# Residual laid by node under the transpose of Y, logits moved forward, seven strip groups

## The chip, the cores and the metric

The kernel runs on the 8 cores of one Trainium2 chip. Each core works on one graph of a batch of 8, with no traffic between cores. The metric is the device time of the slowest core in microseconds (us): 86.73 us for the kernel before, the median of 3 runs (86.58 to 87.03).

## The reference

For each graph: `x` is (2048, 64), `adj` is (2048, 2048), `U` is (2048, 16), all f32.

```python
Ws = 0.5 * (adj + adj.T)
K = Ws * sigmoid(U @ U.T)
d = rsqrt(maximum(K.sum(-1), 1e-12))
y = w_scale * (K * d[:, None] * d[None, :]) @ x
out = layernorm(x + y)          # over the 64 channels, eps 1e-5
```

K is symmetric, and a layernorm does not change when a node's row is scaled (if eps is scaled along). So the kernel computes K @ (d * x) + x / d for each node and normalises that.

## The kernel before

The 2048 nodes are 16 blocks of 128. Only the upper triangle of K is made from inputs: row t (128 nodes) for blocks j >= t. The host packs adj and its transpose side by side, and `CUTS` divides the rows into 32 chunks of 1 to 8 blocks, loaded in order by SyncE (L288 to L295) into 7 slots. VectorE adds the two halves of a chunk (L447) and multiplies the sum into K, where the sigmoid of the logits already lies, with the row's sum as a by-product (L459). The logits tiles (40, L566) and their sigmoids (ScalarE, L364) come ahead of that. The lower triangle comes from the upper one: a strip (L572) is up to four TensorE transposes of K blocks of one column j over the rows of one group (`ROWS_PER_GROUP`), and ScalarE copies it from its bank to K (L367), with its row sum. Six PSUM banks serve the quarters of U (L553), logits and strips in turn, so TensorE is at most six fills ahead of ScalarE.

When all of row t is there, VectorE sums its parts to a degree (L469, L471; `DEGREE_LAG` says how many steps of adds and multiplies later), GpSimd makes r = degree^-0.5 (L333) and Z[t] = r * XW[t] (L335), where XW is x * w_scale (L325), and TensorE accumulates the products of Z[t] and K[t] (L580) into Y, two banks ("parts" 0 and 1 of 8 blocks each), with channels in the partitions. Each tile t has 8 product records, four for each part. x / r (XR) is made by ScalarE for rows 0 to 11 (L373) and by VectorE for the last four (L503), and is added to Y by matmuls with an identity (L594), a pair of rows at a time.

At the end, part by part: ScalarE copies Y to YT (L393), TensorE turns it to nodes in the partitions with a matrix that also subtracts the mean over channels (L605, `centre`), ScalarE squares (L397, L400), VectorE sums (L510) and makes the variance (L516), ScalarE the root (L405), VectorE its reciprocal (L522), and both scale the result (L411, L527), which SyncE stores (L306). ScalarE's order at the end is: take out part 0, take out part 1, squares 0, root 0, normalise 0, squares 1, root 1, normalise 1.

TensorE's order is written out in `ORDER`: u is a quarter of U, l logits tiles, s strips, p a tile's products (p11.0 is one part of it), x a residual pair, k the turn of a part. An engine works strictly in its order; ScalarE empties banks in the order of the fills.

Of the kernel before, what the change touches and what calls it, by code (L numbers as in the profile page):

```python
# [62 lines left out]
def adjacency_resnorm_kernel(nc, x, both, U, w_scale, out):  # L63
# [95 lines left out]
    with ctx:  # L159
# [263 lines left out]
        def _(dve):  # L423
            dve.memset(left[UR:P, :].bitcast(f32), 0.0).then_inc(left_zeroed, 1)
            dve.memset(centre[:, :], 0.0).then_inc(centre_made, 1)
            dve.wait_ge(centre_made, 1)
            for h in range(2):
                dve.memset(centre[C * h:C * (h + 1), C * h:C * (h + 1)], -1.0 / C).then_inc(centre_made, 1)
            dve.wait_ge(ident_made, 2)
            dve.wait_ge(centre_made, 3)  # L430
            dve.tensor_tensor(centre[:, :], centre[:, :], ident[:, :], ALU.add).then_inc(centre_made, 1)
# [109 lines left out]
        def _(pe):  # L541
# [42 lines left out]

            def residual(n):

                if 2 * n < ACT_ROWS:
                    pe.wait_ge(act_divided, 2 * n + 2)
                else:
                    pe.wait_ge(dve_divided, 1)  # L590
                k = next(k for k, (a, b) in enumerate(PARTS) if a <= 2 * n < b)
                at = n - PARTS[k][0] // 2
                for h in range(2):
                    pe.matmul(Y[C * h:C * (h + 1), k, at, :], XR[:, 2 * n + h, :], ident[:, :], start=False, stop=False)  # L594

            def turn(i):
                pe.wait_ge(centre_made, 4)
                pe.wait_ge(yt_copied, i + 1)
# [51 lines left out]
```

## Time and profile before

| | before |
|---|---|
| median of 3 runs | 86.73 us |
| profiled execution | 87.45 us |
| its span, slowest core (3) | 85.3 us |
| spans of the 8 cores | 83.5 to 85.3 us |
| TensorE matmul busy | 64.4 us (76%), 352 records |
| VectorE busy | 57.8 us (68%) |
| ScalarE busy | 52.3 us (61%) |
| GpSimd busy | 27.9 us (33%) |
| HBM read | 18.48 MB |
| chain of waits | DMA 36%, TensorE 36%, VectorE 13% |

The span runs from the first to the last instruction; 2.15 us of the profiled execution lie outside it. Busy shares are averages over stages with different limits, so the stretches below are read one at a time. The ends of matmuls are modelled, and a group of records that follow each other can show an end 0.1 to 0.2 us after the next group's start; the work of TensorE is therefore counted from start to start.

### The profile page before, as it was taken

To read this page: it belongs to the slowest core of one execution; us is meant where nothing else is said; L and a number is where in the kernel's file an instruction comes from. 1 tells how busy PE (TensorE), PEld (TensorE's weight loads), DVE (VectorE), ACT (ScalarE), POOL (GpSimd) and SP (SyncE) were. 2 spreads that over 40 slices of the span, in tenths; PEclk is the share of its full clock that TensorE was granted. 3 is DMA by queue.
4 is the path that set the end of the run, shared out by engine and by line. 5 is a ranking of instruction groups with operands and counts; after the bars stand their busy time and mean duration, and the time that the engine had idled before them with its cause. 6 is when DMAs were issued, how large, how long until landed. Compare 5 with 4: busy or idle time off the path is not lost.

```text
span 85.3 us, 1264 instructions; the slowest of 8 cores (83.5 to 85.3 us)
## 1 busy us (share of the span) xinstructions
PE 64.4 (76%) x352; PEld 36.1 (42%) x352; DVE 57.8 (68%) x147; ACT 52.3 (61%) x159; POOL 27.9 (33%) x47
## 2 busy tenths in 40 slices
PE   0058945101999999999996999999999999996200
PEld 0037722002863269828341399443383344363100
DVE  4780569959879987749997899979999313001660
ACT  6353999500898889999990279940469191116640
POOL 6600080007280091522609018255468332000000
PEclk9999997555589999999999999999999999999975
DMA  1888999999999999999999999997570000000033
GB/s 25 158 198 271 279 348 348 305 327 351 303 343 360 343 326 309 338 326 349 319 277 331 351 347 308 309 301 192 164 164 22 0 8 4 0 0 0 0 123 123
DMA packets 5334, 19.08 MB, mean 224 GB/s; under 512 B 720, under 2 KB 1360, under 8 KB 5072
## 3 DMA queue, kind: packets, MB, share of 16 engines
q1 hardware_dynamic: 5328, 19.01, 70.1%
q8 instruction: 3, 0.05, 0.3%
q14 instruction: 3, 0.02, 0.1%
HBM read 18.48 MB, written 0.52 MB: 223 GB/s over the span
## 4 chain that ended last, share of the span: by engine, by line
DMA 36%; PE 36%; DVE 13%; SPq 4%; issue 3%; ACT 3%; POOL 2%; DVEq 0%
DMA S<-both 36%; PE Y L580 23%; PE BANKS L572 9%; DVE S L447 5%; DVE K L459 3%; SPq L293 2%; PE Y L594 2%; DVE sq_sum L510 1%; POOL r L333 1%; PE BANKS L605 1%; POOL Z L335 1%; ACT S L397 1%; ACT S L393 1%; SPq L301 1%; PE BANKS L566 1%
## 5 line engine op out<-in xcount | busy, mean ns | idle before, releaser
L580 PE MATMUL Y<-K,Z 128*64 128x512 f32 x128 | 30.6, 601 | 0.8 <-POOL Z L335 0.8
L447 DVE TENSOR_TENSOR S<-S 128x512 f32<-128x512 f32 (+7 forms) x32 | 23.3, 727 | 7.0 <-DMA S<-both 6.9
L459 DVE CUSTOM_DVE_ANT_0 K<-K,S 128x512 f32<-128x512 f32 (+7 forms) x32 | 24.7, 773 | 3.5 <-ACT K L364 1.8
L367 ACT ACTIVATE K<-BANKS 128x512 f32<-128x512 f32 (+3 forms) x37 | 19.1, 555 | 12.7 <-PE BANKS L572 12.7
L333 POOL TENSOR_TENSOR r<-deg_c,minus_half 128x1 f32<-128x1 f32 (+1 forms) x15 | 14.0, 930 | 33.6 <-DVE deg_c L471 33.6
L572 PE MATMUL BANKS<-ident,K 128*128 128x128 f32 x120 | 16.9, 282 | 6.6 <-DVE deg_parts L459 5.6
L364 ACT ACTIVATE K<-BANKS 128x512 f32<-128x512 f32 (+3 forms) x40 | 18.9, 558 | 4.1 <-PE BANKS L566 4.1
L572 PEld LDWEIGHTS BANKS<-ident,K 128*128 128x128 f32 x120 | 13.4, 142 | 12.2 <-issue 8.9
L566 PE MATMUL BANKS<-right,left 128*128 128x512 f32 (+3 forms) x40 | 14.9, 470 | 2.1 <-ACT right L360 1.1
L580 PEld LDWEIGHTS Y<-K,Z 128*64 128x64 f32 x128 | 8.1, 136 | 13.2 <-issue 10.1
L566 PEld LDWEIGHTS BANKS<-right,left 128*128 128x128 f32 x40 | 8.3, 230 | 6.6 <-ACT K L364 3.0
L367 ACT ACTIVATION_READ_ACCUMULATOR K<-BANKS 128x1 f32 x37 | 8.9, 244 | 0.0
L335 POOL TENSOR_TENSOR Z<-XW,r 128x64 f32<-128x64 f32 (+1 forms) x15 | 7.9, 524 | 1.2
L553 PE MATMUL BANKS<-ident,K 128*128 128x128 f32 x16 | 4.0, 416 | 4.8 <-DVE K L438 4.8
L510 DVE TENSOR_REDUCE sq_sum<-S 128x6 f32<-128x384 f32 x2 | 1.1, 552 | 7.7 <-ACT S L397 7.7
L553 PEld LDWEIGHTS BANKS<-ident,K 128*128 128x128 f32 x16 | 3.2, 220 | 5.1 <-issue 5.1
L373 ACT ACTIVATE XR<-X,r_inverse 128x64 f32<-128x64 f32 x12 | 3.7, 392 | 2.2 <-POOL r_inverse L342 2.2
L393 ACT ACTIVATE S<-Y 128x512 f32<-128x512 f32 x2 | 1.2, 598 | 6.3 <-PE Y L580 6.3
L325 POOL TENSOR_TENSOR XW<-X,ws 128x1024 f32<-128x1024 f32 x1 | 1.9, 1893 | 7.3 <-DMA X<-x 7.3
L469 DVE TENSOR_REDUCE deg<-deg_parts 128x1 f32<-128x9 f32 (+1 forms) x15 | 2.3, 156 | 2.6 <-ACT K L367 2.5
L594 PEld LDWEIGHTS Y<-ident,XR 128*64 128x64 f32 x32 | 2.1, 136 | 4.2 <-issue 3.8
L594 PE MATMUL Y<-ident,XR 128*64 128x128 f32 x32 | 3.2, 279 | 0.0
(41 smaller groups left out, 34.3 us busy)
## 6 DMA issues: line engine op xcount, KB each, us to landing
S<-both SPq DMA_DIRECT2D x5, 768.0 KB, 16.6
S<-both SPq DMA_DIRECT2D x5, 640.0 KB, 14.7
S<-both SPq DMA_DIRECT2D x6, 512.0 KB, 10.9
S<-both SPq DMA_DIRECT2D x3, 896.0 KB, 14.6
S<-both SPq DMA_DIRECT2D x2, 1024.0 KB, 16.0
S<-both SPq DMA_DIRECT2D x5, 256.0 KB, 6.2
S<-both SPq DMA_DIRECT2D x2, 384.0 KB, 9.4
X<-x SPq DMA_DIRECT2D x1, 512.0 KB, 8.6
```

Source lines behind the costliest of these rows:

```text
L333: pool.tensor_tensor(r[:, own], deg_c[:, own], minus_half.broadcast_to([P, t1 - t0]), ALU.pow).then_inc(r_made, 1)
L335: pool.tensor_tensor(Z[:, own, :], XW[:, own, :], by_node(r, t0, t1), ALU.mult).then_inc(z_made, t1 - t0)
L364: act.activation(K[:, t, blocks(j0, j1)], bank(i)[:, blocks(0, j1 - j0)], ACT.Sigmoid).then_inc(bank_emptied, 1)
L367: act.activation(K[:, j, blocks(a, b)], bank(i)[:, blocks(0, b - a)], ACT.Copy, accum_out=deg_parts[:, j, MOST_PIECES + g:MOST_PIECES + g ...
L373: act.activation(XR[:, t, :], X[:, t, :], ACT.Copy, scale=r_inverse[:, t:t + 1]).then_inc(act_divided, 1)
L447: dve.tensor_tensor(S[:, c % NS, 0:w], S[:, c % NS, 0:w], S[:, c % NS, w:2 * w], ALU.add).then_inc(dve_added, 1)
L459: dve.tensor_tensor_reduce(out=own, in0=own, in1=S[:, c % NS, 0:P * (j1 - j0)], scale=1.0, scalar=0.0, op0=ALU.mult, op1=ALU.add, accum_ou ...
L553: last = pe.transpose(bank(i)[:, blocks(n, n + 1)], M[:, QB * q + n, :], ident[:, :])
L566: pe.matmul(bank(i)[:, blocks(0, j1 - j0)], left[:, blocks(t, t + 1)], right[:, blocks(j0, j1)], start=True, stop=True).then_inc(bank_fill ...
L572: last = pe.transpose(bank(i)[:, blocks(n, n + 1)], K[:, t, blocks(j, j + 1)], ident[:, :])
L580: last = pe.matmul(Y[C * h:C * (h + 1), k, 0:n1 - n0, :], Z[:, t, :], columns[:, h, n0:n1, :], start=(t == 0), stop=(t == T - 1))
L594: pe.matmul(Y[C * h:C * (h + 1), k, at, :], XR[:, 2 * n + h, :], ident[:, :], start=False, stop=False)
```

## The change

x is centred over its channels ahead of everything: VectorE sums it in two pieces of 8 blocks, GpSimd divides by 64 and subtracts. K @ (r * x) of a centred x has a mean of zero over channels, so the matrix `centre` goes, and the turn becomes a plain transpose. w_scale moves into the copy of Y to YT, as the scale of that activation, and XW goes. The residual x / r goes into the same banks that the turn writes, as one matmul with the identity standing and XR moving per bank, by node, and the transposes of YT are added onto it. `ORDER` brings 34 logits tiles ahead of the first product instead of 20; the strip groups are 4, 4, 3, 2, 1, 1, 1 rows (40 strips, before 37, still 120 blocks); the chunks are 30 instead of 32; degrees come at other steps; ScalarE squares part 0 before it takes out part 1.

```diff
-ROWS_PER_GROUP = (4, 4, 4, 2, 1, 1)
+ROWS_PER_GROUP = (4, 4, 3, 2, 1, 1, 1)
-CUTS = ((7, 12), (9,), (10,), (10,), (10,), (11,), (11,), (12,), (12,), (13,), (12,), (14,), (14,), (14,), (15,), ())
+CUTS = ((1, 8), (9,), (8,), (9,), (11,), (11,), (11,), (11,), (11,), (12,), (13,), (12,), (), (14,), (), ())
-X_AFTER = 0
+X_PIECES = ((0, 8), (8, 16))
+X_AFTER = (0, 0)
+X_SUMS_AFTER = (0, 1)
+X_CENTRED_AFTER = (0, 1)
-u0 l1 u1 u2 l1 u3 l4 s1 l2 s1 l12 p0 l3 p1 l2 x1
-l1 s1 l2 s1 l1 s4 l1 s4 p2 s1 l1 s1 l4 s2 p3 l2
-x1 s1 p4 p5 x1 l1 s1 l1 s4 l1 s5 p6 p7 x1 p8 s2
-p9 s5 p10 p11.0 p11.1 s3 p12.1 x1 p12.0 x1 p13.1 p13.0 x1 p14.0 p15.0 p14.1
-x1 k0 p15.1 k1
+u0 l1 u1 u2 u3 l20 s1 l6 s1 l7 p0 l1 p1 s1 l1 s4
+l1 s1 l2 s6 l1 s2 p2 p3 p4 s1 p5 s3 p6 s5 p7 s3
+p8 s5 p9 p10 s2 p11.0 p11.1 s5 p12.0 p12.1 p13.1 p13.0 p14.0 p15.0 g0 k0
+p14.1 p15.1 g1 k1
-DEGREE_LAG = (1, 0, 1, 1, 0, 1, 3, 1, 1, 0, 2, 2, 1, 1, 3, 0)
+DEGREE_LAG = (1, 2, 1, 1, 1, 1, 1, 1, 1, 1, 1, 1, 3, 1, 1, 2)
...
         def fills_before_divide(n):
-            scaled_at = min(i for i, (kind, what) in enumerate(PE_ORDER) if kind == "products" and what[1] == 2 * n + 1)
-            return max(fills_until(scaled_at), fills_until(PE_ORDER.index(("residual", n))) - DIVIDE_AHEAD)
+            return fills_until(min(i for i, (kind, what) in enumerate(PE_ORDER) if kind == "products" and what[1] == 2 * n + 1))
...
-            pool.tensor_tensor(XW[:, :, :].rearrange("p t c -> p (t c)"), X[:, :, :].rearrange("p t c -> p (t c)"),
-                               ws.broadcast_to([P, T * C]), ALU.mult).then_inc(xw_made, 1)
+            def centre_piece(n):
...
+                pool.wait_ge(x_summed, n + 1)
+                pool.tensor_scalar(x_mean[:, own], x_sum[:, own], 1.0 / C, None, ALU.mult).then_inc(x_scaled, 1)
+                pool.wait_ge(x_scaled, n + 1)
+                pool.tensor_tensor(X[:, own, :], X[:, own, :], by_node(x_mean, t0, t1), ALU.subtract).then_inc(x_centred, 1)
...
-                act.activation(YT[:, t0 // 2:t1 // 2, :], Y[:, i, 0:(t1 - t0) // 2, :], ACT.Copy).then_inc(yt_copied, 1)
+                act.activation(YT[:, t0 // 2:t1 // 2, :], Y[:, i, 0:(t1 - t0) // 2, :], ACT.Copy, scale=ws[:, 0:1]).then_inc(yt_copied, 1)
...
             take_out(0)
+            squares(0)
             take_out(1)
-            squares(0)
             root(0)
...
                 multiply(c)
+                for n in range(len(X_PIECES)):
+                    if c == X_SUMS_AFTER[n]:
+                        own = slice(*X_PIECES[n])
+                        dve.wait_ge(x_loaded[n], 16)
+                        dve.tensor_reduce(x_sum[:, own], X[:, own, :], AX.X, ALU.add).then_inc(x_summed, 1)
...
-            def residual(n):
+            def residual(i):
...
+                t0, t1 = PARTS[i]
+                m = t0 + ACT_TILES[i]
+                pe.matmul(bank(NF + 2 * i)[:, 0:C * (m - t0)], ident[:, :], XR[:, t0:m, :], start=True, stop=False)
+                pe.matmul(bank(NF + 2 * i + 1)[:, 0:C * (t1 - m)], ident[:, :], XR[:, m:t1, :], start=True, stop=False)
...
-                    last = pe.matmul(to, YT[:, n, :], centre[:, :], start=True, stop=True)
+                    last = pe.matmul(to, YT[:, n, :], ident[:, :], start=False, stop=n in (m - 1, n1 - 1), is_transpose=True)
```

## Rows read from the trace of the kernel before

**Rows 1.** Windows of 5 us: busy us (count) by engine, PE clock, DMA share, GB/s

```profile
10.00:15.00 5.00, 2.89 (x11) 1.68 (x9) 3.43 (x4) 4.80 (x12) 1.89 (x1) 0.89 0.99 328
15.00:20.00 5.00, 0.34 (x1) 0.00 (x0) 3.78 (x9) 1.03 (x2) 0.30 (x1) 0.50 0.99 323
20.00:25.00 5.00, 4.10 (x14) 3.41 (x14) 4.39 (x8) 3.40 (x10) 3.29 (x4) 0.59 0.98 327
...
45.00:50.00 5.00, 4.24 (x24) 1.67 (x21) 4.00 (x9) 1.00 (x4) 2.04 (x3) 1.00 0.97 346
...
65.00:70.00 5.00, 5.00 (x31) 2.02 (x29) 2.08 (x15) 3.23 (x15) 1.84 (x5) 1.00 0.01 3
```

**Rows 2.** TensorE's timeline: start us, us, line, operation, count, [idle before, its releaser]

```profile
25.21 1.94 PE L580 MATMUL Y<-K,Z 128*64 128x512 f32 x8
...
36.47 1.94 PE L580 MATMUL Y<-K,Z 128*64 128x512 f32 x8
...
47.02 1.94 PE L580 MATMUL Y<-K,Z 128*64 128x512 f32 x8 [0.76 <-POOL Z L335]
...
53.77 3.65 PE L580 MATMUL Y<-K,Z 128*64 128x512 f32 x16
...
62.01 2.07 PE L572 MATMUL BANKS<-ident,K 128*128 128x128 f32 x17
64.01 3.65 PE L580 MATMUL Y<-K,Z 128*64 128x512 f32 x16
```

**Rows 3.** ScalarE's timeline, the same columns

```profile
14.95 1.09 ACT L364 ACTIVATE K<-BANKS 128x512 f32<-128x512 f32 x2
21.60 0.38 ACT L367 ACTIVATE K<-BANKS 128x256 f32<-128x256 f32 x1 [5.57 <-PE BANKS L572]
...
21.97 5.33 ACT L364 ACTIVATE K<-BANKS 128x256 f32<-128x256 f32 x12
...
35.09 0.64 ACT L367 ACTIVATE K<-BANKS 128x512 f32<-128x512 f32 x1
...
35.66 0.65 ACT L367 ACTIVATE K<-BANKS 128x512 f32<-128x512 f32 x1
...
79.49 0.21 ACT L405 ACTIVATE std<-var 128x8 f32<-128x8 f32 x1 [0.56 <-DVE var L516]
...
80.38 0.49 ACT L397 ACTIVATE S<-BANKS 128x384 f32<-128x384 f32 x1
```

**Rows 4.** VectorE's timeline, the same columns

```profile
46.96 0.83 DVE L459 CUSTOM_DVE_ANT_0 K<-K,S 128x640 f32<-128x640 f32 x1
...
48.01 0.82 DVE L447 TENSOR_TENSOR S<-S 128x640 f32<-128x640 f32 x1 [0.20 <-DMA S<-both]
...
50.44 0.15 DVE L469 TENSOR_REDUCE deg<-deg_parts 128x1 f32<-128x9 f32 x1
...
66.47 0.29 DVE L459 CUSTOM_DVE_ANT_0 K<-K,S 128x128 f32<-128x128 f32 x1
```

**Rows 5.** GpSimd's timeline, the same columns

```profile
51.92 0.29 POOL L335 TENSOR_TENSOR Z<-XW,r 128x64 f32<-128x64 f32 x1
```

**Rows 6.** The chain of waits in order of time: start us, us, what

```profile
72.39 0.22 PE Y L594 x4
...
75.40 1.09 PE BANKS L605 x8
76.48 1.03 PE Y L580 x4
...
77.54 0.60 ACT S L393
```

**Rows 7.** Groups by line and shape: count, busy us, mean ns, idle before

```profile
L605 PEld LDWEIGHTS BANKS<-centre,S 128*128 128x128 f32 x16 | 1.9, 191 | 1.8 <-issue 1.8
...
L411 ACT ACTIVATE S<-BANKS,rstd 128x64 f32<-128x64 f32 x4 | 1.0, 311 | 0.5 <-DVE rstd L522 0.5
...
L400 ACT ACTIVATE S<-BANKS 128x64 f32<-128x64 f32 x4 | 0.9, 236 | 0.0
```

More of the change, by code:

```diff
@@ L48 @@
 ACT_ROWS = 12
-DIVIDE_AHEAD = 3
 def chunks_of(T):
@@ L96, in adjacency_resnorm_kernel @@
     PE_ORDER = []
-    tiles_left, strips_left, pairs_left = iter(TILES), iter(STRIPS), iter(range(T // 2))
+    tiles_left, strips_left = iter(TILES), iter(STRIPS)
     for word in ORDER.split():
@@ L105, in adjacency_resnorm_kernel @@
             PE_ORDER += [("strip", next(strips_left)) for _ in range(int(number))]
-        elif kind == "x":
-            PE_ORDER += [("residual", next(pairs_left)) for _ in range(int(number))]
+        elif kind == "g":
+            PE_ORDER.append(("residual", int(number)))
         elif kind == "k":
@@ L114, in adjacency_resnorm_kernel @@
             PE_ORDER += [("products", (k, int(number))) for k in range(NPARTS)]
-    assert next(tiles_left, None) is None and next(strips_left, None) is None and next(pairs_left, None) is None
+    assert next(tiles_left, None) is None and next(strips_left, None) is None
     products_order = [what for kind, what in PE_ORDER if kind == "products"]
@@ L187, in adjacency_resnorm_kernel @@
         ident = sb("ident", [P, P])
-        centre = sb("centre", [P, P])
-        XW = sb("XW", [P, T, C])
+        x_sum = sb("x_sum", [P, T])
+        x_mean = sb("x_mean", [P, T])
         XR = sb("XR", [P, T, C])
@@ L242, in adjacency_resnorm_kernel @@
         ws_loaded = sem("ws_loaded")
-        x_loaded = sem("x_loaded")
+        x_loaded = [sem(f"x_loaded{n}") for n in range(len(X_PIECES))]
+        x_summed = sem("x_summed")
+        x_scaled = sem("x_scaled")
+        x_centred = sem("x_centred")
         ident_made = sem("ident_made")
@@ L259, in adjacency_resnorm_kernel @@
         z_made = sem("z_made")
-        xw_made = sem("xw_made")
         inverse_made = sem("inverse_made")
@@ L298, in _ @@
                 load_chunk(c)
-                if c == X_AFTER:
+                if c == X_AFTER[0]:
                     sp.dma_start(ws[:, :], w_scale.broadcast_to([P, 1])).then_inc(ws_loaded, 16)
-                    sp.dma_start(X[:, :, :], x[:, :, :]).then_inc(x_loaded, 16)
+                for n, (t0, t1) in enumerate(X_PIECES):
+                    if c == X_AFTER[n]:
+                        sp.dma_start(X[:, t0:t1, :], x[:, t0:t1, :]).then_inc(x_loaded[n], 16)
             for i in range(NPARTS):
@@ L321, in _ @@
             pool.wait_ge(const_made, CONSTS)
-            pool.wait_ge(ws_loaded, 16)
-            pool.wait_ge(x_loaded, 16)
-            pool.tensor_tensor(XW[:, :, :].rearrange("p t c -> p (t c)"), X[:, :, :].rearrange("p t c -> p (t c)"),
-                               ws.broadcast_to([P, T * C]), ALU.mult).then_inc(xw_made, 1)
-            pool.wait_ge(xw_made, 1)
+            def centre_piece(n):
+                t0, t1 = X_PIECES[n]
+                own = slice(t0, t1)
+                pool.wait_ge(x_summed, n + 1)
+                pool.tensor_scalar(x_mean[:, own], x_sum[:, own], 1.0 / C, None, ALU.mult).then_inc(x_scaled, 1)
+                pool.wait_ge(x_scaled, n + 1)
+                pool.tensor_tensor(X[:, own, :], X[:, own, :], by_node(x_mean, t0, t1), ALU.subtract).then_inc(x_centred, 1)
             def scale_rows(b):
@@ L334, in scale_rows @@
                 pool.wait_ge(r_made, b + 1)
-                pool.tensor_tensor(Z[:, own, :], XW[:, own, :], by_node(r, t0, t1), ALU.mult).then_inc(z_made, t1 - t0)
+                pool.wait_ge(x_centred, 1 + min(n for n, piece in enumerate(X_PIECES) if t1 <= piece[1]))
+                pool.tensor_tensor(Z[:, own, :], X[:, own, :], by_node(r, t0, t1), ALU.mult).then_inc(z_made, t1 - t0)
             for b in range(len(BATCH)):
+                for n in range(len(X_PIECES)):
+                    if BATCH[b][0] == X_CENTRED_AFTER[n]:
+                        centre_piece(n)
                 scale_rows(b)
@@ L411, in normalise @@
                     act.activation(OUT[:, t, :], act_turned(i)[:, n, :], ACT.Copy, scale=rstd[:, t:t + 1]).then_inc(act_normed, 1)
+            act.wait_ge(ws_loaded, 16)
             take_out(0)
+            squares(0)
             take_out(1)
-            squares(0)
             root(0)
@@ L424, in _ @@
             dve.memset(left[UR:P, :].bitcast(f32), 0.0).then_inc(left_zeroed, 1)
[L425 to L431, printed above, removed]
             dve.wait_ge(u_loaded, 16)
@@ L493, in _ @@
                 multiply(c)
+                for n in range(len(X_PIECES)):
+                    if c == X_SUMS_AFTER[n]:
+                        own = slice(*X_PIECES[n])
+                        dve.wait_ge(x_loaded[n], 16)
+                        dve.tensor_reduce(x_sum[:, own], X[:, own, :], AX.X, ALU.add).then_inc(x_summed, 1)
                 done = degrees_due(c + 2 if AHEAD_FROM <= c < NCH - 1 else c + 1, c + 1, done)
@@ L583, in products, with turn @@
                     last.then_inc(product_done, 1)
-            def residual(n):
[L587 to L598, printed above, removed]
+            def residual(i):
                 bank_free(NF + 2 * i)
                 bank_free(NF + 2 * i + 1)
+                if PARTS[i][0] < ACT_ROWS:
+                    pe.wait_ge(act_divided, min(PARTS[i][1], ACT_ROWS))
+                if PARTS[i][1] > ACT_ROWS:
+                    pe.wait_ge(dve_divided, 1)
+                t0, t1 = PARTS[i]
+                m = t0 + ACT_TILES[i]
+                pe.matmul(bank(NF + 2 * i)[:, 0:C * (m - t0)], ident[:, :], XR[:, t0:m, :], start=True, stop=False)
+                pe.matmul(bank(NF + 2 * i + 1)[:, 0:C * (t1 - m)], ident[:, :], XR[:, m:t1, :], start=True, stop=False)
+            def turn(i):
+                pe.wait_ge(yt_copied, i + 1)
                 n0, n1 = (n // 2 for n in PARTS[i])
```

1 line of the change is left out of this document (removed).

## The prediction, made before the change was run

> **What bounds the kernel now.** I read the windows first. TensorE is busy in all of every 5 us window from 25 to 75 us, as from 65 to 70, except from 45 to 50, where it is 4.24 [rows 1]; from 15 to 20 it does 0.34 us of work and ScalarE 1.03 [rows 1]. So there are four sections. Up to the first product at 25.21 [rows 2] the inputs are the limit (DMA share 0.99 [rows 1]), and TensorE and ScalarE sit idle. From p2 at 36.47 to p6 at 53.77 TensorE is nearly full, but Z still arrives only just in time: p5 waits 0.76 us for it [rows 2]. From p6 to the end of p15.1, at 76.48 + 1.03 = 77.5 [rows 6], TensorE alone is the limit; I call that end T. From T on the chain runs over ScalarE and VectorE to the span's end at 85.3, 7.8 us. In it squares 1 on ScalarE start at 80.38 [rows 3], T + 2.9; from there to the end it is 4.9 us.
>
> **Logits forward.** ScalarE stops at 14.95 + 1.09 = 16.04 and goes on at 21.60, after 5.57 us [rows 3]: TensorE stands at its second strip, which waits for row 1, and the logits behind it wait too. The new order puts 14 more tiles (6144 columns) ahead of p0. 12 sigmoids of together 5376 columns took 5.33 us [rows 3], 0.99 ns for a column, so these take 6.1 us, against 5.57 idle: p0 starts at 25.2 to 25.8, hardly later. Up to p2 the new order has 10 logits tiles (3584 columns, 3.55 us) and 4 strips more than the old one. Strips leave ScalarE every 35.66 - 35.09 = 0.57 us [rows 3], so 2.3 us. That is 5.85 us against the same 5.57, and p2 comes at 36.5 to 37.5 instead of 36.47; I take 37.0. Nothing is gained by then, but 10 tiles and 4 strips have left the stretch behind.
>
> **From p2 to p6.** The old order takes 53.77 - 36.47 = 17.3 us [rows 2]. The new one holds p2 to p5 and four strips with 12 blocks. A tile takes half of two tiles' 3.65 us, 1.8 [rows 2]; 17 blocks of strips take 64.01 - 62.01 = 2.0 us, 0.118 each [rows 2]. So 7.2 + 1.4 and four changes of kind, 9.0 us, and p6 could start at 46. It can't. Z of tile 5 lets p5 go at 47.02 [rows 2], and it comes from inputs whose bytes and order are as before. So TensorE waits there for about 2.5 us, in the place of the work that left; behind it stand the strips, and ScalarE, which would copy them, is idle too. Then p6 needs Z of tile 6, now at 51.92 + 0.29 = 52.2 [rows 5]. This one moves: tile 6's last multiply ends at 46.96 + 0.83 = 47.8, but its degree comes three steps later, at 50.44 [rows 4]. With a lag of 1 it comes behind the next add, at 48.01 + 0.82 = 48.8 [rows 4], 1.6 us sooner: Z6 at 50.6. p5 from 47.0 and three strips (11 blocks; two of them need row 7's first chunk, which is added from 48.01 and multiplied as long again, to 49.7) end by 50.5. So p6 starts at 50.6, 3.2 us earlier. Ends: 49.5, if row 7's first chunk, now 4 blocks and not 5, lands sooner, and 53, if p5 and the strips run at half rate (below). I take 50.6, from the rows of just these chunks.
>
> **From p6 to T.** Old: 77.5 - 53.77 = 23.7 us. The strips left for this stretch grow from 27 to 52 blocks: 25 x 0.118 = +2.95. Five residual pairs leave, 0.22 each [rows 6]: -1.1. The turn of part 0 took 1.09 for 8 records [rows 6]; as 4 transposes it takes 4 x 0.118 + 0.1 = 0.55: -0.5. New is g0: two matmuls, 4 records, 1024 columns. It lies under the copy of part 0, which the turn now waits for with no product between: 0.60 [rows 6] + 0.1 = +0.7. A record of 512 columns takes 1.8 / 8 = 0.225, so g0 takes 0.45 if only its columns count, and 0.45 + 4 weight loads of 0.19 [rows 7] = 1.2 if every load shows. A record of the old turn took 1.09 / 8 = 0.14 for 128 columns, 0.08 above its columns, so I take 0.45 + 4 x 0.08 = 0.8, about covered. Sum 25.8, T = 50.6 + 25.8 = 76.4: 1.1 us earlier.
> The Trainium skill, "TensorE: Matmul & The Clock Gate", Part 2, says that the engine pulls a weight load ahead of running matmuls, so that it is hidden; by that g0 takes 0.45 and T stays at 76.4, as the copy is longer. The turn's 0.14 for a record [rows 6] does not agree.
>
> **Does the rest keep pace?** VectorE's multiplies end at 66.47 + 0.29 = 66.8 [rows 4]. It has two chunks less and two sums of x more. An add of 640 columns takes 0.82 [rows 4], so a sum of 512 takes 0.7 at most; both lie before 16 us, where VectorE is busy 3.43 of 5 us [rows 1] and waits for inputs. That cover gone, they would cost 1.4. GpSimd's centring takes the place of XW's product of the same size in the same stretch. TensorE must wait if the last Z is late: p6 at 50.6 and 17.4 us of work put the last five strips at 67.2 to 68.0, five short copies at 0.37 each (21.60 to 21.97 [rows 3]) end at 69.4, and degree, r and Z take 52.2 - 50.44 = 1.8 [rows 4, 5]: 71.2. p14 is due at 71.6. That is 0.4 us of slack, so T can't win much more than 1.5.
>
> **The tail.** Squares 0 now run while TensorE does p14.1 and p15.1, 1.8 us, and are over at T. Then part 1 is copied: 0.60 [rows 6], and a scale from memory costs at most 0.311 - 0.236 = 0.08 more (a copy of 64 columns with one, a square without [rows 7]). From root 0 to squares 1 it took 80.38 - 79.49 = 0.9 [rows 3]. So squares 1 can start at T + 1.6. g1 takes to T + 0.8 and the turn 0.55, T + 1.4: covered. T + 1.6 instead of T + 2.9: 1.3 us. Ends: 0.9, if g1 takes 1.2, and 1.4.
>
> **The granted clock.** It was at 2.4 GHz up to some point between 10 and 15 us, where TensorE did 2.89 us of work (mean 0.89), at 1.2 GHz through the idle stretch and 0.59 from 20 to 25 [rows 1]. It did not fall through the 0.76 us wait at 47 [rows 1, 2]. The new wait for Z5 is three times that. At half rate p5 and the strips behind it lose up to 1.8 + 1.4 us, of which p6's own wait for Z6 hides some. Ends 0 and 2.5 on T; I take 0.4, nearer to nothing, because the loss is over as soon as Z6 is late enough.
> The Trainium skill, same page, "HAM oscillation", says that a kernel that waits between its bursts of matmuls begins each burst throttled. By that the 2.5 us wait gives back part of what the moved logits win. Rows 1 agree for the idle stretch before 21 us; no row has a wait of 2.5 us in the dense part.
>
> **Sum**, against the profiled execution: -1.1 + 0.4 - 1.3 = -2.0, 87.45 - 2.0 = 85.45 us. That execution lies 0.7 above the median of the runs; from there 86.73 - 2.0 = **84.7 us**.
>
> **Rivals.** A: the middle wins more. p6 starts at 49.5, the clock stays, T comes 2.0 earlier, and the tail gives 1.4: 83.3. For it: rows 4 have the chunk that p6 waits for. Against: the 0.4 us of slack at p14. B: the middle wins nothing, because Z5 or Z6 comes later than I read it, or the longer strips behind p7 and p8 wait for multiplies; the tail alone is left, 86.73 - 1.3 = 85.4, and 86.6 where T is 1.2 later. For it: VectorE's end at 66.8 hardly moves. C, slower: the clock falls in the wait for Z5 and stays at 1.2 GHz through p5, its strips, p6 and the strips behind it, as it stayed from before 15 to after 20 us [rows 1]. That is 1.8 + 1.4 + 1.8 + 2.4 = 7.4 us of work, done in twice the time. Without any loss the time would be 84.3; half of 7.4 gives 88.0, and from a loss of 2.9 on the change is slower. Against: dense work from 25 us on had the full clock again. D: the logits don't fill the idle 5.57 us, and p2 slips by 2 us; the slip goes into the wait for Z5, and the time is the forecast's.
>
> **Chances.** Forecast with D, 84.0 to 85.3: 0.47; A 0.15; B 0.23; C 0.10; anything else, near no change, 0.05. About 0.5% (86.3 to 87.2) can't be told from no change. Faster: 0.47 + 0.15 + 0.16 of B = 0.78; same 0.07 + 0.05 = 0.12; slower 0.10. The range of 8 in 10 leaves out C, the upper end of B and half of A's spread: 83.3 to 86.5.
>
> **What would show it.** ScalarE busy between 16 and 21.6; p2 near 37; a wait of 2 us or more for Z ahead of p5, and the clock there; p6 3 us earlier; 25.8 us from p6 to T; squares 1 at T + 1.6. The prediction is wrong if Z5 moves away from 47, if the clock stays down, or if T does not come earlier.

## The result and the profile after

| | before | changed |
|---|---|---|
| median of 4 runs | 86.88 us (86.58 to 87.39) | 85.83 us (85.79 to 85.90) |
| profiled execution, span of its slowest core | 87.45, 85.3 (core 3) | 85.79, 83.9 (core 5) |
| ratio to before, 95% interval | | 0.9874 [0.9824, 0.9924] |
| ratio to before on another chip (f1 below) | | 0.997 [0.9939, 1.0001] |

The change is faster, by 1.05 us, where 2.0 was forecast; on the second chip it was not clearly faster at all. 85.83 lies inside the range of 83.3 to 86.5 and 1.1 above the predicted point. The ratios are of fast executions alone; the profiled one of f4 below is a slow one, more than 1.5% above the fastest of its kernel.

The windows of the changed kernel on core 5 (busy us and count of PE, PEld, DVE, ACT, POOL; PE clock, DMA share, GB/s), to be held against [rows 1]:

```profile
15.00:20.00 5.00, 4.71 (x13) 2.08 (x12) 3.76 (x5) 5.00 (x12) 0.00 (x0) 1.00 0.99 304
20.00:25.00 5.00, 4.68 (x16) 2.98 (x17) 3.85 (x5) 5.00 (x16) 3.86 (x4) 0.66 1.01 332
25.00:30.00 5.00, 1.69 (x9) 0.45 (x5) 4.62 (x9) 1.54 (x5) 2.29 (x2) 1.00 1.01 350
30.00:35.00 5.00, 4.59 (x17) 2.01 (x18) 4.44 (x10) 1.10 (x5) 3.16 (x4) 0.66 1.00 332
```

ScalarE's idle stretch before 21 us is filled, as forecast (5.00 instead of 1.03). But a new hole stands from 25 to 30: TensorE does 1.69 us of work there, and ScalarE 1.54. TensorE's timeline of core 5 shows what it waits for, and the rest of the way to the tail (columns as in [rows 2]):

```profile
24.50 1.94 PE L588 MATMUL Y<-K,Z 128*64 128x512 f32 x8
26.36 0.33 PE L574 MATMUL BANKS<-right,left 128*128 128x128 f32 x1
30.41 3.21 PE L588 MATMUL Y<-K,Z 128*64 128x512 f32 x8 [3.72 <-POOL Z L342]
33.55 0.90 PE L580 MATMUL BANKS<-ident,K 128*128 128x128 f32 x3
...
41.63 5.37 PE L588 MATMUL Y<-K,Z 128*64 128x512 f32 x24
46.94 0.44 PE L580 MATMUL BANKS<-ident,K 128*128 128x128 f32 x2
47.30 1.94 PE L588 MATMUL Y<-K,Z 128*64 128x512 f32 x8
...
50.83 1.94 PE L588 MATMUL Y<-K,Z 128*64 128x512 f32 x8
52.70 2.40 PE L580 MATMUL BANKS<-ident,K 128*128 128x128 f32 x20
55.03 1.94 PE L588 MATMUL Y<-K,Z 128*64 128x512 f32 x8
...
73.62 0.49 PE L603 MATMUL BANKS<-XR,ident 128*128 128x128 f32 x2
```

p1 waits 3.72 us for Z of tile 1 and then runs mostly at 1.2 GHz (granted clock 0.58 in this stretch): 33.55 - 30.41 = 3.1 us to the next start, where p0 took 26.36 - 24.50 = 1.9. p2 follows at 41.6 on this core, and p5 finds its Z there: the wait that I had forecast at 47 us is gone on cores 5 and 1, because TensorE is late. On the other six it is there, 0.49 to 1.71 us long, at full clock. Core 0:

```profile
45.68 1.94 PE L588 MATMUL Y<-K,Z 128*64 128x512 f32 x8 [1.71 <-POOL Z L342]
```

VectorE and GpSimd say why Z1 is late (the first fence is VectorE, the second GpSimd, both on core 5):

```profile
12.96 1.09 DVE L462 CUSTOM_DVE_ANT_0 K<-K,S 128x896 f32<-128x896 f32 x1
...
22.36 1.09 DVE L450 TENSOR_TENSOR S<-S 128x896 f32<-128x896 f32 x1 [0.99 <-DMA S<-both]
23.60 1.71 DVE L462 CUSTOM_DVE_ANT_0 K<-K,S 128x896 f32<-128x896 f32 x1
...
27.21 0.16 DVE L472 TENSOR_REDUCE deg<-deg_parts 128x1 f32<-128x10 f32 x1
```

```profile
10.14 1.04 POOL L333 TENSOR_TENSOR X<-X,x_mean 128x512 f32<-128x512 f32 x1
...
22.57 1.79 POOL L333 TENSOR_TENSOR X<-X,x_mean 128x512 f32<-128x512 f32 x1
27.64 1.64 POOL L339 TENSOR_TENSOR r<-deg_c,minus_half 128x1 f32<-128x1 f32 x1 [3.28 <-DVE deg_c L474]
29.35 1.01 POOL L342 TENSOR_TENSOR Z<-X,r 128x64 f32<-128x64 f32 x1
```

Row 1's last multiply is over at 25.3, and its degree comes only at 27.21, behind the next add and multiply: `DEGREE_LAG` of tile 1 went from 0 to 2. The multiply itself took 1.71 us, where the same shape took 1.09 at 12.96; it began while GpSimd subtracted the mean from the second piece of x. That subtraction in turn began during VectorE's add and took 1.79, where the first piece, with VectorE waiting for inputs, took 1.04. GpSimd was free again at 24.4 and waited 3.28 us for the degree, so the subtraction delays Z1 only through the multiply. Core 0 shows the same two times, 1.71 and 1.72; on cores 1 and 6, where the multiply began 0.04 us before the subtraction, the multiply took 1.09 and the subtraction 1.95.

The tail on ScalarE, and the end of the chain of waits (start us, us, what), both on core 5:

```profile
77.13 0.69 ACT L403 ACTIVATE S<-Y,ws 128x512 f32<-128x512 f32 x1 [0.98 <-PE Y L588]
...
78.62 0.49 ACT L407 ACTIVATE S<-BANKS 128x384 f32<-128x384 f32 x1
```

```profile
73.69 0.42 PE BANKS L603 x2
74.11 0.65 PE BANKS L604 x2
74.75 0.46 PE BANKS L612 x4
...
79.14 0.56 DVE sq_sum L518
79.76 0.41 issue
80.37 0.22 ACT std L415
```

Squares 1 start 78.62 - 77.13 = 1.49 us behind T, where before it was 2.84 (80.38 in [rows 3], the copy at 77.54 in [rows 6]). But a pause of 0.41 us that waits for nothing stands between the sum of part 1 and its variance.

To compare kernels I read six points on all eight cores: the starts of p1, p2, p5 and p6; T, here the start of ScalarE's copy of part 1; and the end. Medians over the cores of each profiled execution, in us, with the ratio of times to the kernel before on the same chip:

| kernel | p1 | p2 | p5 | p6 | T | T - p6 | end - T | ratio, 95% |
|---|---|---|---|---|---|---|---|---|
| before | 27.3 | 35.9 | 45.7 | 52.7 | 76.3 | 23.6 | 7.9 | 1 |
| changed | 28.6 | 38.2 | 45.8 | 49.3 | 75.7 | 26.3 | 7.0 | 0.9874 [0.9824, 0.9924] |
| e1_swap_only | 27.3 | 36.0 | 45.6 | 52.1 | 75.8 | 23.6 | 6.8 | 0.9882 [0.9836, 0.9928] |
| e2_no_swap | 28.5 | 39.2 | 46.2 | 49.8 | 76.1 | 26.3 | 8.2 | 1.0101 [1.0067, 1.0135] |
| e3_degree1_early | 26.4 | 38.1 | 45.9 | 49.8 | 76.3 | 26.6 | 6.9 | 0.99 [0.9849, 0.9952] |
| e4_degree6_late | 28.2 | 38.1 | 45.5 | 50.9 | 77.2 | 26.3 | 6.8 | 1.0113 [1.0043, 1.0183] |
| e5_no_residual | 28.4 | 39.5 | 45.6 | 49.5 | 76.7 | 26.6 | 6.8 | 0.9935 [0.9893, 0.9978] |
| e6_dve_pad | 28.7 | 39.1 | 46.2 | 49.7 | 76.3 | 26.6 | 6.4 | 0.9941 [0.9905, 0.9977] |
| e7_logits_only | 27.0 | 35.0 | 44.9 | 52.0 | 75.7 | 23.7 | 8.0 | 0.9952 [0.9914, 0.9991] |
| e8_degrees_at_once | 26.8 | 38.2 | 45.3 | 49.9 | 76.6 | 26.5 | 6.8 | 0.9974 [0.9929, 1.0018] |
| f1_changed_kernel | 28.7 | 39.0 | 45.6 | 49.5 | 75.8 | 26.4 | 6.8 | 0.997 [0.9939, 1.0001] |
| f2_swap_and_logits | 27.1 | 34.5 | 44.4 | 51.3 | 75.1 | 23.7 | 7.0 | 0.9839 [0.9792, 0.9886] |
| f3_degree1_and_pad | 26.6 | 38.1 | 45.9 | 49.5 | 76.6 | 26.5 | 6.4 | 0.9952 [0.9912, 0.9992] |
| f4_old_strip_groups | 28.5 | 38.8 | 45.9 | 49.6 | 80.0 | 30.6 | 6.8 | 1.0449 [1.0388, 1.0509] |

p6 comes 3.4 us earlier, T - p6 is 2.7 longer, and of the middle 0.6 is left at T (0.4 on the slowest core, 77.54 to 77.13). But each row is a single execution, and that of the kernel before lay high: e1, whose middle is the old one, has T 0.5 earlier too. So a difference of some 0.5 us in T is not shown by this table.

The spans of all cores in all the executions behind the ratios say more. The median core took 83.7 us in the kernel before (mean of 19 executions on the chip of f1), 83.1 in f1 (12) and 82.3 in f2 (6). Less end - T from the table, T is at 75.8, 76.3 and 75.3 us, an estimate from these rows; for e2 on its own chip it is 76.3 against 75.8 before. By this the changed kernel's T is not earlier than the old one but some 0.5 us later on f1's chip. On the chip of the table above, its 1.05 us are little more than the 0.9 by which end - T fell. So its gain is the tail's.

### The profile page after: what moved, and what is told of

It is laid out like the page before. It is cut to its first block, busy times and chain, and to the rows that moved or that the text cites. A ratio compares the mean times of both kernels' runs of the same rounds, so it can differ in the third digit from the quotient of the medians.

```text
span 83.9 us, 1212 instructions; the slowest of 8 cores (81.3 to 83.9 us)
## 1 busy us (share of the span) xinstructions
PE 68.5 (82%) x320; PEld 35.2 (42%) x320; DVE 57.4 (68%) x139; ACT 52.6 (63%) x165; POOL 31.1 (37%) x50
## 4 chain that ended last, share of the span: by engine, by line
PE 31%; issue 28%; POOL 22%; DMA 8%; DVE 3%; ACT 2%; SPq 2%; POOLq 0%; DVEq 0%
PE Y L588 22%; POOL r L339 11%; DMA X<-x 8%; PE BANKS L580 8%; POOL Z L342 5%; POOL X L333 3%; POOL r_inverse L352 1%; DVE x_sum L501 1%; ACT S L403 1%; PE BANKS L604 1%; DVE sq_sum L518 1%; DVE S L535 1%; SPq L302 1%; ACT S L421 1%; POOL x_mean L331 1%
## 5 line engine op out<-in xcount | busy, mean ns | idle before, releaser
L588 PE MATMUL Y<-K,Z 128*64 128x512 f32 x128 | 31.2, 622 | 3.8 <-POOL Z L342 3.7
L450 DVE TENSOR_TENSOR S<-S 128x640 f32<-128x640 f32 (+7 forms) x30 | 23.0, 768 | 6.4 <-DMA S<-both 6.3
L339 POOL TENSOR_TENSOR r<-deg_c,minus_half 128x1 f32<-128x1 f32 (+1 forms) x15 | 15.3, 1019 | 31.6 <-DVE deg_c L474 31.6
L462 DVE CUSTOM_DVE_ANT_0 K<-K,S 128x640 f32<-128x640 f32 (+7 forms) x30 | 23.6, 790 | 3.1 <-ACT K L374 1.5
L574 PE MATMUL BANKS<-right,left 128*128 128x512 f32 (+3 forms) x40 | 16.8, 489 | 1.8 <-DVE right L444 1.0
L342 POOL TENSOR_TENSOR Z<-X,r 128x64 f32<-128x64 f32 (+1 forms) x15 | 7.7, 515 | 1.2
L472 DVE TENSOR_REDUCE deg<-deg_parts 128x1 f32<-128x10 f32 (+1 forms) x15 | 2.3, 156 | 3.4 <-ACT K L377 3.4
L403 ACT ACTIVATE S<-Y,ws 128x512 f32<-128x512 f32 x2 | 1.4, 687 | 3.8 <-PE Y L588 3.8
L371 ACT ACTIVATE left<-BANKS 64x512 fp32r<-64x512 f32 x4 | 2.4, 590 | 1.0 <-PE BANKS L561 0.9
L333 POOL TENSOR_TENSOR X<-X,x_mean 128x512 f32<-128x512 f32 x2 | 2.8, 1416 | 0.2
```

The lines of the kernel that those rows point to most:

```text
L333: pool.tensor_tensor(X[:, own, :], X[:, own, :], by_node(x_mean, t0, t1), ALU.subtract).then_inc(x_centred, 1)
L339: pool.tensor_tensor(r[:, own], deg_c[:, own], minus_half.broadcast_to([P, t1 - t0]), ALU.pow).then_inc(r_made, 1)
L342: pool.tensor_tensor(Z[:, own, :], X[:, own, :], by_node(r, t0, t1), ALU.mult).then_inc(z_made, t1 - t0)
L450: dve.tensor_tensor(S[:, c % NS, 0:w], S[:, c % NS, 0:w], S[:, c % NS, w:2 * w], ALU.add).then_inc(dve_added, 1)
L462: dve.tensor_tensor_reduce(out=own, in0=own, in1=S[:, c % NS, 0:P * (j1 - j0)], scale=1.0, scalar=0.0, op0=ALU.mult, op1=ALU.add, accum_ou ...
L574: pe.matmul(bank(i)[:, blocks(0, j1 - j0)], left[:, blocks(t, t + 1)], right[:, blocks(j0, j1)], start=True, stop=True).then_inc(bank_fill ...
```

## The experiments

My theory after the result: the gain is the tail's, and what the middle wins ahead of p6 is lost behind it. Rivals: the late p1 costs the middle its gain; Z6, not TensorE, sets p6; the residual matmuls or the pause in the tail eat what was won. The kernels ran in three groups, e1 to e4, e5 to e8 and f1 to f4, each on one chip beside the kernel before. The changed kernel itself ran beside f2 to f4 only (as f1); its variants e2 to e6 and e8 can be held against it only across chips, and between two chips its own ratio went from 0.9874 to 0.997.

**The tail alone** (e1), and the change without it (e2, the same two lines swapped back):

```diff
             take_out(0)
+            squares(0)
             take_out(1)
-            squares(0)
```

> The kernel before, with one change: ScalarE squares part 0 before it takes out part 1. Theory 1 (the tail carries most of the gain): squares 0 take 0.9 us and fit between the turn of part 0 (ends at 76.4) and T at 77.5, so squares 1 move from T + 2.8 to about T + 1.9, where the old turn of part 1 ends. 0.9 to 1.0 us faster, ratio to before 0.988 to 0.990. Theory 2 (the gain comes from the middle, logits and strips): the squares delay the copy of part 1 and the swap alone gives nothing, ratio 0.998 to 1.002.

> The changed kernel with ScalarE's old order at the end (take out 0, take out 1, squares 0). Theory 1 (the tail carries most of the gain): squares 1 go back to T + 2.8, 1.2 to 1.3 us slower than the changed kernel, ratio to before 1.000 to 1.003. Theory 2 (the middle carries it): less than 0.3 us slower than the changed kernel, ratio about 0.988 to 0.991.

One line of the kernel before, moved, gives 0.9882, about as much as the whole change. ScalarE of e1:

```profile
77.17 0.60 ACT L393 ACTIVATE S<-Y 128x512 f32<-128x512 f32 x1
...
79.04 0.49 ACT L397 ACTIVATE S<-BANKS 128x384 f32<-128x384 f32 x1 [0.38 <-PE BANKS L605]
```

Squares 1 come 1.87 us behind T here and wait 0.38 for the old turn; in the changed kernel the shorter turn and the residual are over by then (1.49). All the rest of the change, without the swap, is slower than the kernel before on the same chip: 1.0101, more than the 1.003 that theory 1 allowed.

**The late p1** (e3):

```diff
-DEGREE_LAG = (1, 2, 1, 1, 1, 1, 1, 1, 1, 1, 1, 1, 3, 1, 1, 2)
+DEGREE_LAG = (1, 0, 1, 1, 1, 1, 1, 1, 1, 1, 1, 1, 3, 1, 1, 2)
```

> The changed kernel with the degree of tile 1 at once (lag 0, as before) instead of two steps later. Both theories: Z of tile 1 comes about 2 us sooner and the wait at p1 shrinks from 1 to 4 us to under 1.5. Theory 1 (all slips up to p4 go into the wait for Z of tile 5): p2 1 to 2 us earlier, p5 and the end where they were, ratio to before within 0.003 of the changed kernel's. Theory 2 (the late p1 and the half clock behind it cost time at the end): 0.5 us or more faster than the changed kernel.

p1 starts 2.2 us earlier in the median of the cores, p2 at the same time (1 to 2 us earlier was expected), and T is not earlier. TensorE of e3, core 7:

```profile
26.59 1.94 PE L588 MATMUL Y<-K,Z 128*64 128x512 f32 x8
...
31.58 3.48 PE L580 MATMUL BANKS<-ident,K 128*128 128x128 f32 x16 [2.35 <-DVE deg_parts L462]
...
46.28 1.94 PE L588 MATMUL Y<-K,Z 128*64 128x512 f32 x8 [0.98 <-POOL Z L342]
```

The wait moved on: to the strips that need row 3's last multiply (2.35 us, and a granted clock of 0.53 behind it), and to p5. So the p1 wait isn't what the change lost; it is one of several places where TensorE waits for the inputs.

**Is it Z6 that sets p6, and p6 that sets T?** Tile 6's degree three steps late again, as before the change (e4), and the degrees of tiles 1, 4, 5 and 6 with no lag at all (e8):

```diff
-DEGREE_LAG = (1, 2, 1, 1, 1, 1, 1, 1, 1, 1, 1, 1, 3, 1, 1, 2)
+DEGREE_LAG = (1, 2, 1, 1, 1, 1, 3, 1, 1, 1, 1, 1, 3, 1, 1, 2)
```

```diff
-DEGREE_LAG = (1, 2, 1, 1, 1, 1, 1, 1, 1, 1, 1, 1, 3, 1, 1, 2)
+DEGREE_LAG = (1, 0, 1, 1, 0, 0, 0, 1, 1, 1, 1, 1, 3, 1, 1, 2)
```

> The changed kernel with the degree of tile 6 three steps behind its last multiply, as before, instead of one. Theory 1 (Z of tile 6 sets p6, and TensorE is full from p6 to T): p6 1.5 us later, T and the time 1.0 to 1.6 us later, ratio to before 0.998 to 1.006. Theory 2 (the last Z, from VectorE's end, sets T): p6 later, T and the time the same as the changed kernel within 0.4 us, ratio 0.986 to 0.992.

> The changed kernel with the degrees of tiles 1, 4, 5 and 6 at once behind their last multiply, where they came one or two steps later. Theory 1 (Z of tiles 5 and 6 set p5 and p6, and T follows p6 by 26.3 us): p6 0.4 to 0.9 us earlier and the time too, ratio to before 0.977 to 0.984. Theory 2 (VectorE's end and the last Z set T): p6 earlier, T and the time within 0.3 us of the changed kernel's, ratio 0.984 to 0.991.

In e4 p6 waits 1.4 to 2.2 us for Z6 on seven of the eight cores, comes 1.6 later, and T is 1.5 later: T follows p6 by 26.3 in both. So the lag of 1 was worth what it was forecast to be. No lag at all gives nothing more: p6 is not earlier, and 0.9974 is what neither theory allowed. TensorE of e8, core 0:

```profile
46.88 1.94 PE L588 MATMUL Y<-K,Z 128*64 128x512 f32 x8 [1.59 <-POOL Z L342]
48.75 0.55 PE L580 MATMUL BANKS<-ident,K 128*128 128x128 f32 x3
50.46 1.06 PE L580 MATMUL BANKS<-ident,K 128*128 128x128 f32 x8 [1.16 <-DVE deg_parts L462]
51.45 1.94 PE L588 MATMUL Y<-K,Z 128*64 128x512 f32 x8
```

Now p5 waits for its Z, and the strips ahead of p6 wait for row 7's first chunk (1.16 us). With Z6 out of the way the next wait for inputs takes its place. In the changed kernel Z6 is ready 0.05 to 0.54 us ahead of p6 on the eight cores, so Z6 and TensorE's own strips are done nearly together.

**The residual** (e5): the two g0 and the two g1 matmuls left out, so the residual x / r is missing from what is computed, and the transposes start their banks afresh.

```diff
-                pe.matmul(bank(NF + 2 * i)[:, 0:C * (m - t0)], ident[:, :], XR[:, t0:m, :], start=True, stop=False)
-                pe.matmul(bank(NF + 2 * i + 1)[:, 0:C * (t1 - m)], ident[:, :], XR[:, m:t1, :], start=True, stop=False)
```

> The changed kernel without the four matmuls that lay x / r into the banks; the residual is left out of the result, all else runs as it did. Theory 1 (the residual lies under the copies of Y and shows only by what it exceeds them, 0.97 against about 0.8 us): T 0.2 to 0.3 us earlier, part 1's turn covered by ScalarE anyway, the time 0.1 to 0.4 us shorter than the changed kernel's. Theory 2 (its 1.9 us lie on the path): 1 us or more shorter.

TensorE of e5, core 6:

```profile
75.09 0.63 PE L610 MATMUL BANKS<-ident,S 128*128 128x128 f32 x4 [0.96 <-ACT S L403]
75.65 1.94 PE L588 MATMUL Y<-K,Z 128*64 128x512 f32 x8
78.47 0.63 PE L610 MATMUL BANKS<-ident,S 128*128 128x128 f32 x4 [0.88 <-ACT S L403]
```

The turns wait 0.96 and 0.88 us for the copies instead. From the turn's start to p14.1 it takes 75.65 - 75.09 = 0.56, so with the wait 1.52 us lie between the products, as much as the changed kernel has with the residual (75.14 - 73.62). T - p6 is 26.36 us on three cores and never shorter, 26.30 with the residual. So on TensorE's path the residual costs nothing; the 0.2 to 0.3 us that theory 1 expected at T did not come. The ratio, 0.9935, says nothing of it: e6 on the same chip has 0.9941 with the residual, but without the pause of 0.37 us that the next experiment takes away.

**The pause in the tail** (e6): eight memsets of one column at the head of VectorE's stream, which move all its later instructions by eight places. Their scratch tile is declared ahead of the small tiles of the tail, among them the sums and the variance, so these can lie elsewhere in SBUF too.

```diff
+            for n in range(8):
+                dve.memset(pad[:, n:n + 1], 0.0)
```

> The changed kernel with eight one-column VectorE memsets of a scratch tile at its very start, under the first load. The variance of part 1 starts 0.47 us behind its sum in the changed kernel and 0.1 behind it before. Theory 1 (the gap comes from where the instruction stands in VectorE's stream): with eight instructions more ahead, the gap at that variance falls back to 0.1 and 0.3 to 0.4 us are won, or it moves to another place. Theory 2 (the variance waits for ScalarE's accumulated sums): the gap stays at 0.47, the time is the changed kernel's within 0.2 us.

VectorE of e6, core 6:

```profile
79.20 0.55 DVE L521 TENSOR_REDUCE sq_sum<-S 128x6 f32<-128x384 f32 x1 [0.41 <-ACT S L408]
79.86 0.17 DVE L527 SCALAR_TENSOR_TENSOR var<-sq_sum,eps_deg 128x8 f32<-128x8 f32 x1
```

The variance starts 0.66 us behind the start of the sum; in the changed kernel it was 80.17 - 79.14 = 1.03. So these memsets take 0.37 us away, on all eight cores, and end - T falls to 6.4. Theory 2 is out. That it is the place in the stream, and not the place of the tiles, was not separated, and what the engine does in the pause no row shows.

**The logits alone** (e7), in the kernel before; strips, groups and degrees as they were:

```diff
-u0 l1 u1 u2 l1 u3 l4 s1 l2 s1 l12 p0 l3 p1 l2 x1
-l1 s1 l2 s1 l1 s4 l1 s4 p2 s1 l1 s1 l4 s2 p3 l2
-x1 s1 p4 p5 x1 l1 s1 l1 s4 l1 s5 p6 p7 x1 p8 s2
+u0 l1 u1 u2 u3 l20 s1 l6 s1 l7 p0 l1 p1 x1
+l1 s1 l1 s1 s4 l1 s4 p2 s1 l1 s1 l1 s2 p3
+x1 s1 p4 p5 x1 s1 s4 s5 p6 p7 x1 p8 s2
```

> The kernel before, with the logits moved forward as in the change and all else in its old order (strips, groups, residual, degrees, tail). Theory 1 (p6 comes from inputs: the strips ahead of it need row 7, Z of tile 6 its late degree): ScalarE's idle stretch is filled, TensorE waits ahead of p5 or the strips behind it, p6 at most 0.4 us earlier, ratio to before 0.994 to 1.002. Theory 2 (TensorE's total work sets the time): 2 us or more earlier, ratio 0.977 or less.

p2, p5, p6 and T all come 0.6 to 0.9 us earlier than in the one execution of before, and nothing behind p6 grows: 0.9952. Held against e1, which has the old middle, p6 and T of this execution are the same within 0.1; over all executions the median core's span is 0.4 us shorter than before on this chip (83.65 to 83.24), so the gain at T is some 0.5 us (an estimate, with end - T of 7.9 and 8.0). TensorE of e7, core 0:

```profile
44.76 3.24 PE L580 MATMUL Y<-K,Z 128*64 128x512 f32 x8 [2.15 <-POOL Z L335]
47.78 0.65 PE L594 MATMUL Y<-ident,XR 128*64 128x128 f32 x4
48.35 4.28 PE L572 MATMUL BANKS<-ident,K 128*128 128x128 f32 x36
```

Here is the forecast's wait for Z5 and the half clock behind it, on p5 (47.78 - 44.76 = 3.0 instead of 1.8, granted clock 0.58), on another tile than in the changed kernel. p6 and T are not later for it.

**Both good edits in the kernel before** (f2), beside the changed kernel (f1) on the same chip; f3 is the changed kernel with e3's and e6's edits; f4 is the changed kernel with the old groups:

```diff
-ROWS_PER_GROUP = (4, 4, 3, 2, 1, 1, 1)
+ROWS_PER_GROUP = (4, 4, 4, 2, 1, 1)
-p8 s5 p9 p10 s2 p11.0 p11.1 s5 p12.0 p12.1 p13.1 p13.0 p14.0 p15.0 g0 k0
+p8 s6 p9 p10 p11.0 p11.1 s3 p12.0 p12.1 p13.1 p13.0 p14.0 p15.0 g0 k0
```

> The changed kernel itself, as the measure for the three that follow. Both theories: 0.987 to 0.992 of the kernel before, end of the products (T) at 75.7 in the median of the cores, 26.3 us behind the start of p6, and 7.0 us from T to the end.

> The kernel before with two edits: the 14 logits tiles forward, and squares of part 0 ahead of the copy of part 1 on ScalarE. Centring, residual, chunks, strip groups and degrees stay as they were. Theory 'the tail pays, and only part of the logits' gain arrives': the two single gains add up, T 0.5 us earlier and T to end 1.1 shorter, 85.1 to 85.4 us, ratio 0.982 to 0.986, which is better than the whole change. Rival 'the parts need each other': the whole change is at least as good, ratio 0.988 or more here.

> The changed kernel with the degree of tile 1 two steps earlier and eight one-column memsets at the head of VectorE's stream. Theory 'p1 is covered by the wait for Z of tile 5, and the pause ahead of the variance is a matter of the place in the stream': p1 and p2 earlier by some 2 us and 0.1 us, T as in the changed kernel within 0.3, the pause ahead of the variance of part 1 is 0.1 us and not 0.47, T to end 6.5; ratio 0.3 to 0.5% below the changed kernel's. Rival 'p1 counts': T 0.7 us earlier or more and ratio 1% or more below.

> The changed kernel with the old strip groups of 4, 4, 4, 2, 1 and 1 rows: 37 strips instead of 40, the same 120 blocks; six strips of rows 8 to 11 behind p8, three behind p11. Theory 'the stretch from p6 to T is TensorE's own work': blocks are the same, so p6 to T stays at 26.3 within 0.3 and the time within 0.5% of the changed kernel's. Rival 'the seven groups make the strips available earlier and keep p11 to p15 from waiting': p6 to T longer by 0.5 us or more, with idle time ahead of p11 to p13 or of the strips behind them.

f2 took 85.05 us against 86.28 for f1 and 86.67 before: 0.9839, the best of all, 0.9839 / 0.997 = 0.987 of the changed kernel. f3 has no pause (end - T 6.4), and 0.9952 [0.9912, 0.9992], within the intervals of f1: the early p1 gives nothing at T here either (76.6 against 75.8). f4 took 90.68 us, 1.0449 [1.0388, 1.0509], and p6 to T is 30.6 us instead of 26.4: the rival has the direction, but the idle time lies ahead of p9 and not of p11 to p13. TensorE of f4, core 1:

```profile
57.94 0.52 PE L580 MATMUL BANKS<-ident,K 128*128 128x128 f32 x3 [0.49 <-DVE deg_parts L462]
61.17 2.81 PE L580 MATMUL BANKS<-ident,K 128*128 128x128 f32 x17 [2.70 <-DVE deg_parts L462]
63.90 6.24 PE L588 MATMUL Y<-K,Z 128*64 128x512 f32 x24
```

Six strips stand ahead of p9 here, five of rows 8 to 11 and one of row 12. With a group of four rows they want row 11's multiplies, 2.70 us late; behind them p9 starts at 63.9, where the cores of f1 have it at 59.5 to 62.5. The kernel before, with the same groups, does p9 ahead of all six. So the third group of three rows is what lets strips of rows 8 to 10 stand ahead of p9; f4 says nothing of what the groups are worth with the strips behind p9.

TensorE from 25 to 50 and from 50 to 75 us, on the slowest core each (columns as in the windows above): the kernel before, the changed kernel, f2.

```profile
25.00:50.00 25.00, 24.24 (x139) 12.81 (x138) 20.57 (x42) 19.79 (x60) 8.51 (x12) 1.00 0.99 332
```

```profile
25.00:50.00 25.00, 21.06 (x114) 10.81 (x111) 22.02 (x48) 13.36 (x47) 12.33 (x15) 0.93 1.00 335
50.00:75.00 25.00, 24.89 (x139) 11.64 (x137) 16.81 (x61) 14.29 (x55) 10.89 (x20) 1.00 0.44 145
```

```profile
25.00:50.00 25.00, 22.54 (x143) 12.72 (x142) 22.11 (x48) 16.03 (x54) 8.59 (x12) 1.00 0.99 328
```

This is the account of the middle in these three executions. From 50 to 75 us next to nothing is idle in any of them (24.99 busy in the kernel before, 24.96 in f2). Before 50 us TensorE is idle for 25 - 24.24 = 0.8 us in the kernel before, 3.9 in the changed one and 2.5 in f2. T on these cores is 77.54, 77.13 and 75.43, so TensorE's busy time from 25 us to T is 51.8, 48.1 and 47.9. The change did take 3.7 us of busy time out of the stretch (the 48.1 still hold the 1.3 us that p1 lost at half clock); 3.2 us came back as idle time, nearly all before 50 us, and T moved by 0.4. f2 has as little work and 1.5 us less idle time, and it did the 33 blocks of rows 4 to 7 ahead of p6, which there starts 1.8 us later than in f1, with 2.7 less behind it. A part of the idle time of f2 lies ahead of p5 and of these strips, 1.34 and 0.60 us:

```profile
44.63 1.94 PE L580 MATMUL Y<-K,Z 128*64 128x512 f32 x8 [1.34 <-POOL Z L335]
...
47.86 3.79 PE L572 MATMUL BANKS<-ident,K 128*128 128x128 f32 x33 [0.60 <-DVE deg_parts L459]
```

The cores also differ more in the changed kernel. f1's fastest core and its slowest in the profiled execution (core, span, granted clock), where f2's cores lie between 81.1 and 82.4:

```profile
core 2: 82.0 us, clock 0.982
core 3: 85.0 us, clock 0.965
```

Over all executions behind the ratios the slowest core lies 2.4 us above the fastest in f1, 1.6 in the kernel before and 1.5 in f2. A metric that takes the slowest core pays for such a spread. What makes it was not settled; f3, whose p1 doesn't wait for a late degree, still spreads from 81.7 to 84.1. Nor was it tried which of the rest (centring, chunks, groups, the strips moved behind p6) costs the 1.3% that f2 has over f1.

## Why the prediction was right in its sign and short in its size

- **The tail: right as far as squares 1.** -1.3 forecast; measured 2.84 - 1.49 = 1.35. Alone in the old kernel it gives 0.9882 (e1), and taken out of the new one it makes end - T 8.2 instead of 7.0 (e2). **One term that failed** is that all of it reaches the end: end - T fell by 0.9, because the pause of 0.37 ahead of the variance (e6) was not there before.
- **Logits: right.** ScalarE's idle stretch is filled, and p0 came at 24.5, a little ahead of the 25.2 to 25.8 forecast.
- **p6: right.** 50.6 instead of 53.77 on one core, -3.2; measured -3.4 in the median, and -2.8 against e1, which has the old middle. On core 5 Z6 is ready at 50.77 and p6 starts at 50.83, as the forecast has it, and e4 confirms the lag's part, 1.6 us. (The four strips from p2 to p6 hold 13 blocks, not the 12 of the prediction.)
- **p6 to T: mis-sized.** +2.1 forecast (23.7 to 25.8), +2.7 measured. The first 20 of the 52 blocks took 55.03 - 52.70 = 2.33 us, 0.117 each, as put, but the four shorter groups behind them, of 7, 15, 3 and 7, took 0.91, 1.79, 0.48 and 0.92 from start to start, 0.13 each: +0.3 in all; g0 and the turn of part 0 together cost 75.14 - 73.62 = 1.52 us between products, against 1.08 for the old turn, +0.44 where +0.2 was put. g0 itself took 0.97 from start to start (0.8 forecast), but e5 has the same 1.52 without it: what was put too small is the copy with its hand-overs, 0.96 instead of 0.7. On cores 0, 2 and 3 rival B's reason shows besides: strips ahead of p9 wait 0.28 to 0.52 us for multiplies.
- **p2, and the wait for Z5: wrong in place, right in effect.** p2 was put at 37.0 and came at 38.2, because of a wait at p1 that the prediction doesn't have. The diff had it in plain sight: the lag of tile 1 goes from 0 to 2. Nor did the centring stay in the stretch of XW's product, as the prediction had it (11.0 to 12.9 us on core 3 before): its second piece ran at 22.57, beside row 1's add and multiply. The 2.5 us at Z5 shrank to nothing on the slowest core and to 0.49 to 1.71 on six others; as in rival D, though for another cause and not with its time, the slip went into that wait, and e3 and f3 show that undoing it gains nothing at T.
- **T: the step that failed.** -1.1 and +0.4 of clock make -0.7. The profiled executions give -0.6 in the median of the cores and -0.4 on the slowest, but e1 has -0.5 with the old middle, and over all executions on f1's chip T came out some 0.5 us later (75.8 to 76.3, the estimate above). By the prediction's own sign, a T that does not come earlier, this part is wrong: what p6 wins, the longer way from p6 to T takes back. The clock's loss came at p1, not at p5 (e7 has it at p5): 1.3 us there on the slowest core; and e3, with p1 at full clock, has T no earlier.
- **Which case it was.** The time is that of rival B, "the tail alone is left": 85.4 to 86.6, and e1 and e2 show it most plainly. That the forecast's range holds it is in part luck: the range reaches well into this rival. The forecast's sum took the terms one by one, on one core of one execution that lay 0.7 us above the median; the differences of the profiled executions (-1.7) are nearer to it than those of the medians (-1.05).

The two rules weighed in the prediction can now be set beside rows. g0's two records of 384 columns took 0.65 us and its two of 128 columns 0.42; by their columns alone all four would take 0.45. By the Trainium skill, "TensorE: Matmul & The Clock Gate", Part 2, the engine pulls weight loads ahead of running matmuls where their row groups don't conflict or the load goes to the background buffer, so that the next tile's weights load while this tile's matmul runs; for g0 the trace does not show them hidden, 1.07 us against 0.45. p1, behind its wait of 3.72 us, took 3.1 us where p0 took 1.9. By the Trainium skill, same page, "HAM oscillation", bursts behind a long wait begin throttled; the trace agrees there. Not each wait of some 2 us does it: p5 of e7 ran at 0.58 behind 2.15 us, p1 on core 0 of the changed kernel at full clock behind 2.20.

## What to carry to other kernels

Where the inputs feed a tightly packed engine, work moved out of its way can turn into waits, unless something else can be done during them: so ask which work is free to stand in each wait, and keep there what has to be done anyway, rather than let a critical step pass it. Then take the parts of a large change one at a time: two edits of this one, one line of ScalarE's order and the place of 14 logits tiles, take 1.6% off on a chip where the whole takes 0.3%. And look up every degree and wait that the diff moves, not only those that the theory speaks of.

## What was not expected of the hardware

- VectorE paused 0.41 to 0.47 us between a sum and the variance that reads it, on all cores of the changed kernel, and only 0.10 with eight small instructions (and their scratch tile) put ahead: an edit that has nothing to do with an instruction can change what it costs.
- Where VectorE and GpSimd overlapped, the one that began later took longer: VectorE's multiply of 896 columns took 1.71 us behind a running subtraction of GpSimd and 1.09 where it began first; the subtraction took 1.95 then, and 1.04 without VectorE.
- A bank that a matmul starts can be added to by transposes: 4 transposes on top of g0 took 0.46 us in the chain, where the 8 records of the old turn took 1.09.
